# Small-head attention in eight groups of heads, GpSimd's remainders behind the scaled rows, and an output maximum by matmuls

## The edit

- In `small_head_attention` the work goes by eight groups of four heads of one batch element. Plain scores are one head and 128 queries a step, in banks 6 and 7; 16 of the 64 steps stand beside the stacking of the heads, the other 48 go two to a unit beside the first 24 units. Each group's maxima are split, turned, copied and moved by DMA on their own.
- The second half of the split of the queries goes from VectorE to GpSimd, and stacking uses four banks where it used two.
- Half of the output's turning and scaling (the first batch element) goes between the last units.
- In the expert layers of layers 1 to 3 and in layer 2's self-attention GpSimd waits until VectorE has written the normalised rows before it forms the first remainders; the router's root on GpSimd (layer 3) comes behind the first two remainders.
- The maximum over partitions of layer 3's output goes from a GpSimd reduction to a transposition, a VectorE reduction of one row and a matmul with ones.
- Layer 3's context values use PSUM bank 3 in place of bank 7.

```diff
@@ -984,9 +984,10 @@
                     cut(j, j % SLOTS)
             else:
                 norm.gpsimd(pool)
-                router.gpsimd(pool)
+                pool.wait_ge(norm.normed.sem, norm.normed.at(TT))
                 for j in range(2):
                     cut(j, j)
+                router.gpsimd(pool)
...
-        m_rest, m_parts = sb("m_rest", [P, TT, H]), sb("m_parts", [P, TT, 3, H], BF16)
-        m_turned = sb("m_turned", [3 * H, T], BF16)
+        m_rest, m_parts = sb("m_rest", [P, 2, 4]), sb("m_parts", [P, 2, 2, 3, 4], BF16)
+        m_turned = sb("m_turned", [12, 2, S], BF16)
...
-        PAIRS, FIRST = H, 8
-        STEPS = PAIRS + 2 * H
-        EACH = 3
-        LAST = (2 * H - FIRST) // EACH
-        between = {n: range(PAIRS + FIRST + EACH * n, PAIRS + FIRST + EACH * (n + 1)) for n in range(LAST)}
-
-        def plain_step(n):
-
-            if n < PAIRS:
-                return 0, n % 2, 2 * (n // 2), 2, 2 * (n % 2)
-            return 1, (n - PAIRS) // H, (n - PAIRS) % H, 1, 6 + n % 2
+
+        STEPS = 8 * GROUPS
+        AHEAD = 16
+        units = [(b, g, kt) for b in range(B) for g in range(G) for kt in range(KTILES)]
+        PLAIN_UNITS = (STEPS - AHEAD) // 2
+
+        def plain_step(p):
+
+            return p // 32, p % 2, 4 * (p // 8 % G) + p % 8 // 2, 6 + p % 2
...
+            if norm is not None:
                 norm.gpsimd(pool)
-                if beside is not None:
-                    beside.fill(pool)
-                    pool.wait_ge(q_split.sem, q_split.at(KT))
-                    beside.bias_l2_values(pool)
+            if beside is not None:
+                beside.fill(pool)
+            pool.wait_ge(q_split.sem, q_split.at(1))
+            split_parts(pool, nc.gpsimd, c.pool_own, qT[:, 1, :], [q_parts[:, i, 1, :] for i in range(3)],
+                        rest[:, 1, :]).then_inc(q_split.sem, 1)
+            if beside is not None:
+                beside.bias_l2_values(pool)
...
+        def out_bank(t):
+            return (6, 7, 0, 1)[t]
+
+        def m_bf(i):
+
+            return ps[0:12, 4 + i % 2, 256:384].bitcast(BF16)
 
         @block.sync
         def _(sp):
             if beside is not None:
                 beside.load(sp)
-            for b in range(B):
-                sp.wait_ge(m_kept.sem, m_kept.at(b + 1))
+            for i in range(GROUPS):
+                b, g = i // G, i % G
+                sp.wait_ge(m_kept.sem, m_kept.at(i + 1))
                 for part in range(3):
-                    sp.dma_start(q_stack[STACK + part:STACK + part + 1, :, b * S:(b + 1) * S],
-                                 m_turned[part * H:(part + 1) * H, b * S:(b + 1) * S]).then_inc(m_stacked[b].sem, 16)
+                    sp.dma_start(q_stack[STACK + part:STACK + part + 1, 4 * g:4 * g + 4, b * S:(b + 1) * S],
+                                 m_turned[4 * part:4 * part + 4, i % 2, :]).then_inc(m_stacked[i % 2].sem, 16)
...
             def stack(h):
                 pe.wait_ge(q_split.sem, q_split.at(h // 8 + 1))
-                if h >= 2:
-                    pe.wait_ge(q_kept.sem, q_kept.at(h - 1))
+                if h >= 4:
+                    pe.wait_ge(q_kept.sem, q_kept.at(h - 3))
                 for part in range(3):
-                    last = nc.tensor.matmul(ps[0:STACK, 4 + h % 2, :], c.stack_sel[:, h % 8, part, :],
+                    last = nc.tensor.matmul(ps[0:STACK, h % 4, :], c.stack_sel[:, h % 8, part, :],
                                             q_parts[:, part, h // 8, :], start=part == 0, stop=part == 2)
...
-            def plain_scores(n):
-                b, half, h0, heads, bank = plain_step(n)
-                if n < PAIRS:
-                    pe.wait_ge(q_kept.sem, q_kept.at(h0 + heads))
-                if n >= PAIRS:
-                    pe.wait_ge(m_kept.sem, m_kept.at(1))
-                if n >= 2 and n - PAIRS not in (0, 1):
-                    pe.wait_ge(maxed.sem, maxed.at(n - 1))
+            def plain_scores(p):
+                b, half, h, bank = plain_step(p)
+                if p < AHEAD:
+                    pe.wait_ge(q_kept.sem, q_kept.at(h + 1))
+                if p >= 2:
+                    pe.wait_ge(maxed.sem, maxed.at(p - 1))
...
-            def turn_maxima(b):
-                pe.wait_ge(m_split.sem, m_split.at(b + 1))
-                pe.wait_ge(maxed.sem, maxed.at((PAIRS, STEPS)[b]))
-                for t in (2 * b, 2 * b + 1):
-                    last = nc.tensor.transpose(m_bf[0:3 * H, (t % 2) * P:(t % 2 + 1) * P],
-                                               m_parts[:, t].rearrange("p a h -> p (a h)"), c.ident_bf[:])
+            def turn_maxima(i):
+                pe.wait_ge(m_split.sem, m_split.at(i + 1))
+                if i >= 2:
+                    pe.wait_ge(kept.sem, kept.at(i - 1))
+                for half in range(2):
+                    last = nc.tensor.transpose(m_bf(i)[:, half * P:(half + 1) * P],
+                                               m_parts[:, i % 2, half].rearrange("p a h -> p (a h)"), c.ident_bf[:])
                 last.then_inc(m_transposed.sem, 1)
 
             def turned_scores(n):
                 b, g, kt = units[n]
+                i = n // KTILES
                 if n < 2:
-                    pe.wait_ge(maxed.sem, maxed.at(PAIRS))
+                    pe.wait_ge(q_kept.sem, q_kept.at(H))
                 else:
                     pe.wait_ge(exped.sem, exped.at(n - 1))
-                if n % 16 == 0:
-                    pe.wait_ge(m_stacked[b].sem, m_stacked[b].at(48))
+                if kt == 0:
+                    pe.wait_ge(m_stacked[i % 2].sem, m_stacked[i % 2].at(48 * (i // 2 + 1)))
...
+                if kt == 0:
+                    pe.wait_ge(m_kept.sem, m_kept.at(n // KTILES + 1))
...
+            def turn_out(t):
+                pe.wait_ge(kept.sem, kept.at(G * (t // 2 + 1)))
+                for g in range(G):
+                    last = nc.tensor.transpose(ps[:, out_bank(t), g * P:(g + 1) * P], outT[:, g, t * P:(t + 1) * P],
+                                               c.ident[:])
+                last.then_inc(turned.sem, 1)
+
+            stack(0)
+            stack(1)
+            for p in range(AHEAD):
+                plain_scores(p)
+                if p + 2 < H:
+                    stack(p + 2)
+                if p == 10:
+                    turn_maxima(0)
             turned_scores(0)
             for n in range(len(units)):
-                plain = between.get(n, ())
                 if n + 1 < len(units):
                     turned_scores(n + 1)
-                for p in plain[0:1]:
-                    plain_scores(p)
+                if n < PLAIN_UNITS:
+                    plain_scores(AHEAD + 2 * n)
                 mix(n)
-                for p in plain[1:]:
-                    plain_scores(p)
-                if n == LAST:
-                    turn_maxima(1)
-                if beside is not None and n == 3 * LAST - 4:
+                if n < PLAIN_UNITS:
+                    plain_scores(AHEAD + 2 * n + 1)
+                if n % KTILES == 0 and n // KTILES + 1 < GROUPS:
+                    turn_maxima(n // KTILES + 1)
+                if beside is not None and n == PLAIN_UNITS + 2:
+                    pe.wait_ge(maxed.sem, maxed.at(STEPS))
                     beside.sum_means(pe)
-            for t in range(TT):
-                pe.wait_ge(kept.sem, kept.at(len(units) // KTILES))
-                for g in range(G):
-                    last = nc.tensor.transpose(ps[:, t, g * P:(g + 1) * P], outT[:, g, t * P:(t + 1) * P], c.ident[:])
-                last.then_inc(turned.sem, 1)
+                if n in (PLAIN_UNITS + 4, PLAIN_UNITS + 5):
+                    pe.wait_ge(maxed.sem, maxed.at(STEPS))
+                    if beside is not None:
+                        pe.wait_ge(beside.mean_ready.sem, beside.mean_ready.at(4))
+                    turn_out(n - PLAIN_UNITS - 4)
+            for t in (2, 3):
+                turn_out(t)
...
+            def keep_maxima(i):
+                act.wait_ge(m_transposed.sem, m_transposed.at(i + 1))
+                nc.scalar.copy(m_turned[:, i % 2, :], m_bf(i)).then_inc(m_kept.sem, 1)
             for h in range(H):
                 act.wait_ge(head_stacked.sem, head_stacked.at(h + 1))
-                nc.scalar.copy(q_stack[0:STACK, h, :], ps[0:STACK, 4 + h % 2, :]).then_inc(q_kept.sem, 1)
-
-            def keep_maxima(b):
-                act.wait_ge(m_transposed.sem, m_transposed.at(b + 1))
-                nc.scalar.copy(m_turned[:, b * S:(b + 1) * S], m_bf[0:3 * H, 0:S]).then_inc(m_kept.sem, 1)
-            keep_maxima(0)
+                nc.scalar.copy(q_stack[0:STACK, h, :], ps[0:STACK, h % 4, :]).then_inc(q_kept.sem, 1)
+                if h == 12:
+                    keep_maxima(0)
+
             for n, (b, g, kt) in enumerate(units):
                 _, nq = span(kt)
-                if n == LAST + 3:
-                    keep_maxima(1)
```

(133 more changed lines are left out.)

8 lines of the change are left out of this document (5 added, 3 removed).

## The program it belongs to

```python
# layer 1 (layer 3: 4 key heads for 16 query heads, no mask, quantised q, k, v and output)
scores = einsum('bhqd,bhkd->bhqk', qh, kh) / sqrt(16)
attn   = softmax(where(causal, scores, -10000.))
out    = einsum('bhqk,bhkd->bhqd', attn, vh)
# layer 3, each of its four projections
y     = einsum('bnd,od->bno', x, sign(w - mean(w))) + b
gamma = max(abs(y))
y     = clip(y * 127 / (gamma + 1e-5), -127 + 1e-5, 127 - 1e-5)
# before every stage
h = (x - mean(x)) / sqrt(var(x) + 1e-5)
```

## Baseline

| what | value |
|---|---|
| median of 3 runs | 929.46 us (927.97 to 929.95) |
| the profiled execution, its time | 930.0 us |
| its span in the trace | 928.2 us |
| TensorE busy | 783.2 us (84%) |
| VectorE busy | 542.2 us (58%) |
| ScalarE busy | 292.9 us (32%) |
| GpSimd busy | 241.3 us (26%) |
| granted clock, mean | 0.92 |
| chain that ended last, TensorE's share | 72% |
| the same, VectorE's share | 19% |

### Its profile

How to read it: one execution, slowest core, us unless ns; L and a number is a source line. 1 busy time by engine, 2 the same in 40 slices (tenths; PEclk the granted TensorE clock), 3 DMA queues, 4 the chain that set the end, 5 groups by cost and what they waited for, 6 DMA issues and landing times.

```text
span 928.2 us, 13128 instructions
## 1 busy us (share of the span) xinstructions
PE 783.2 (84%) x4554; PEld 583.9 (63%) x4583; DVE 542.2 (58%) x1158; ACT 292.9 (32%) x499; POOL 241.3 (26%) x142
## 2 busy tenths in 40 slices
PE   6898795899889999369999994899996779737997
PEld 3666685444578866258888883788884323325886
DVE  5677875873465561545656656555555875256555
ACT  1233230436533202133434322233320336513331
POOL 3504350100144225032223301245530000013451
PEclk9999998979989999779999998799997779956999
DMA  9601355000222002331111002132220000002210
GB/s 321 166 4 48 65 83 72 1 2 3 91 84 85 23 1 52 106 132 46 46 46 45 11 1 70 43 93 85 85 79 6 0 2 2 1 23 68 85 51 23
DMA packets 23115, 52.24 MB, mean 56 GB/s; under 512 B 3235, under 2 KB 7715, under 8 KB 23075
## 3 DMA queue, kind: packets, MB, share of 16 engines
q1 hardware_dynamic: 23075, 51.71, 20.2%
HBM read 49.01 MB, written 2.49 MB: 55 GB/s over the span
## 4 chain that ended last, share of the span: by engine, by line
PE 72%; DVE 19%; issue 3%; ACT 3%; POOL 2%; DMA 0%; DVEq 0%; ACTq 0%; POOLq 0%
PE ps L893 20%; PE ps L902 10%; PE ps L1279 3%; PE ps L1261 3%; PE ps L1818 3%; PE ps L1232 3%; PE ps L1781 3%; DVE l3x_top L1355 2%; PE ps L1807 2%; PE ps L1734 2%; PE ps L1216 2%; PE ps L1736 2%; PE ps L1735 2%; PE ps L352 2%; PE ps L1519 2%
## 5 line engine op out<-in xcount | busy, mean ns | idle before, releaser
L978 POOL TENSOR_TENSOR l2f_w_rest<-slots,l2f_w_top 128x768 fp32r<-128x768 f32 x25 | 52.5, 2104 | 65.7 <-ACT l2f_w_top L934 51.2
L1855 POOL TENSOR_TENSOR l2a_w_rest<-l2a_w,l2a_w_top 128x1536 fp32r<-128x1536 f32 (+1 forms) x16 | 38.0, 2375 | 116.5 <-ACT l2a_w_top L1882 115.8
L352 PE MATMUL ps<-ident,h 128*128 128x128 f32 x80 | 17.6, 386 | 58.2 <-DVE h L314 36.7
L352 PEld LDWEIGHTS ps<-ident,h 128*128 128x128 f32 x80 | 13.6, 203 | 61.2 <-DVE h L314 29.3
L893 PE MATMUL ps<-h_top,l2f_w_top 128*128 128x512 f32 x100 | 44.9, 449 | 0.0
L978 POOL TENSOR_TENSOR l0f_w_rest<-slots,l0f_w_top 128x768 fp32r<-128x768 f32 x16 | 32.1, 2016 | 47.7 <-ACT l0f_w_top L934 47.7
L1355 DVE TENSOR_REDUCE l3x_top<-ps 128x1 f32<-128x512 f32 (+1 forms) x48 | 39.1, 864 | 9.0 <-PE ps L1232 8.8
L978 POOL TENSOR_TENSOR l3f_w_rest<-slots,l3f_w_top 128x768 fp32r<-128x768 f32 x16 | 32.9, 2063 | 35.8 <-ACT l3f_w_top L934 32.1
L1023 DVE TENSOR_TENSOR l2f_acted<-l2f_acted,ps 128x512 f32<-128x512 f32 x25 | 17.2, 688 | 42.5 <-PE ps L893 42.5
L1355 DVE TENSOR_REDUCE l1x_top<-ps 128x1 f32<-128x384 f32 (+3 forms) x48 | 35.7, 776 | 10.7 <-PE ps L1236 10.4
L1967 DVE COPY l_kT<-ps 128x384 f32<-128x384 f32 x32 | 16.4, 553 | 42.3 <-PE ps L1793 42.3
(11 more groups left out here) (478 smaller groups left out, 2355.6 us busy)
## 6 DMA issues: line engine op xcount, KB each, us to landing
slots<-in_moe_w SPq DMA_DIRECT2D x55, 384.0 KB, 3.1
l2a_w<-in_l2a_w SPq DMA_DIRECT2D x8, 768.0 KB, 4.4
k_stack<-in_fp_w SPq DMA_DIRECT2D x8, 384.0 KB, 12.0
k_stack<-l0x_k_bounce SPq DMA_DIRECT2D x12, 256.0 KB
l2a_w<-in_l2a_w SPq DMA_DIRECT2D x8, 256.0 KB, 3.1
z<-in_fp_s SPq DMA_DIRECT2D x4, 384.0 KB
k_stack<-in_fp_s SPq DMA_DIRECT2D x4, 384.0 KB
l0x_k_bounce<-l0x_k_parts SPq DMA_DIRECT2D x3, 512.0 KB, 4.1
```

Source lines behind the costliest of these rows:

```text
L352: last = self.nc.tensor.transpose(self.c.ps[:, k, t * P:(t + 1) * P], piece, self.c.ident[:])
L978: nc.gpsimd.tensor_tensor(w_rest[:, slot, :], slots[:, slot, :], w_top[:, slot, :], ALU.subtract)\
L1855: nc.gpsimd.tensor_tensor(w_rest[:, slot, lo:hi], w[:, slot, lo:hi], w_top[:, slot, lo:hi], ALU.subtract).then_inc(cut.sem, 2)
```

## Measured

New time over old: 0.9883, so faster.

The changed kernel takes 918.74 us, the median of 4 runs (914.87 to 919.51), beside 928.73 us for the kernel before in the same rounds. The ratio is 0.9883 with a 95% interval of 0.9851 to 0.9914, so 10.9 us less by the ratio. The profiled execution took 919.44 us, with a span of 917.7 us and a mean granted clock of 0.932; before's took 930.0 us, with 928.2 us and 0.920.

A forecast was written before the change was run, and what follows sets the result against it. Layer 1's and 3's attention was taken to alternate between VectorE's maxima and TensorE. Gains of 7.5 + 4.5 + 4.5 + 0.3 + 1, put at about 17.5 us, gave 912 us, range 905 to 919.

The forecast's parts named there:

- layer 3's attention: Spreading the maxima over 24 units and moving half of the output's scaled pieces ahead gains about 7.5 us.
- the lead-in: Layer 3's attention: falls from some 31 us to 17.5, as 16 stackings with 16 steps, bound by TensorE.
- The 24 units with two plain steps: Layer 3's attention: 1.8 us a unit, with two steps and its share of the splitting of maxima.
- the last eight units: Layer 3's attention: 8 units at 1.2 us each, within 53 us for all units.
- The output behind the units: Layer 3's output, with half of its four scaled pieces moved ahead: 0.5 us shorter.
- the old units: Layer 3's attention in the kernel before: the units take 46.5 us, against 53 after the change.
- the rival: Attention: each group's maxima arrive late, stalling TensorE 2.5 us for each of fourteen groups; 935 us; chance of slower 0.03.
- Layer 1's attention: Same form as layer 3's, but ends behind ScalarE's signs of layer 3's weights: gains 4.5 us.
- GpSimd beside the normalised rows: Layer 2, two places on the chain: GpSimd's waiting gives back about 2.2 us each, 4.5 in all.
- the same move: Layer 3's expert layer, where the router's matmuls bound the start: GpSimd's waiting gains 0.3 us.
- The output's maximum by matmuls: Layer 3's output: costs some 0.6 us more than the reduction, but 1.64 us of issue goes: gains 1 us.
- That pause: The 1.64 us of issue before GpSimd's next root, behind layer 3's output, should go with the reduction.

The follow-up runs named there:

- its repeat: The changed kernel run once more, unchanged, in other executions: 917.48 us (917.32 to 918.52), a ratio of 0.9882.
- three variants: Changed kernel with one transfer for a group's maxima (914.71 us) or layer 3's split on VectorE (916.06); kernel before with the new attention alone (920.32).
- its variants: Changed kernel with one transfer in place of three for a group's maxima (914.71 us), or with layer 3's second half of the split on VectorE (916.06 us).

## Review

### Why the prediction was right, and which of its terms were not

The forecast was 912 us, between 905 and 919, by a sum of gains put at 17.5 us (its terms add up to 17.8); the kernel takes 918.7 us, a ratio of 0.9883 (0.9851 to 0.9914). The direction was right, and the time lies at the upper edge of the range. **The main cause of the gain is the one named: the maxima are spread, and GpSimd no longer runs beside the normalised rows.** With the new attention alone the kernel took 920.32 us, a ratio of 0.9922 (0.9897 to 0.9947); with the old attention and the rest of the change 924.91 us, 0.9951 (0.9931 to 0.9971); the product, 0.9874, is the whole within the intervals. By stages, the two attentions take 8.6 us less and the two stretches with layer 2's normalised rows 5.5 us less. The sum came out 7 us too large, and two things account for most of that: layer 3's attention gave 3.1 us where 7.5 were forecast, and 2.9 us were lost again in layer 1's expert layer, for which the forecast had no term.

1. **Layer 3's attention, forecast 7.5 us, measured 3.1.** A unit is the turned scores, exponentials and value mixing of four heads for one block of keys; a plain step gives the scores from which VectorE takes one head's row maxima for 128 queries; the lead-in is the time from the first stacking (the matmuls that bring a head's query parts under each other) to the first turned scores. The 24 units with two plain steps took 43.6 us from the first to the one behind the last; the forecast, 24 x 1.8 = 43.2, held. The lead-in took 19.4 us in place of 17.5. With the second half of the split of the queries on VectorE in place of GpSimd it took 17.66, so nearly all of that difference is GpSimd's pause (point 6). The step that failed is the last eight units, taken at 1.2 us each, 9.6 in all, as if TensorE stayed full there. They took 14.2 us. The timeline of the changed kernel shows two of the waits:

```profile
785.59 0.27 PE L1248 MATMUL ps<-ident_bf,l3x_m_parts 128*12 128x128 bf16 x2 [1.02 <-DVE l3x_outT L1411]
...
789.26 0.60 PE L1266 MATMUL ps<-l3x_q_stack,k_stack 99*128 99x256 bf16 x4 [1.11 <-DMA l3x_q_stack<-l3x_m_turned]
```

   The bracket is the idle time ahead and what ended it. TensorE waits 1.02 us for VectorE before it can turn the last group's maxima, and 1.11 us for their transfer. These are 2.1 of the 4.6 us that were missed; two turnings of the output stand among the same units, and the rest was not taken apart. A unit price read where TensorE was full was carried into a stretch where the last group's trip of maxima and the output's turnings come between.

   These misses sum to 6.9 us, more than the 4.4 that were missed in all, because two other terms were off the other way. The output behind the units became 1.25 us shorter where 0.5 were forecast, and the old units, put at 46.5 us (a figure that no row shows), took 48.4: in the kernel before they began at half clock, to which TensorE had fallen in the wait for the maxima (granted 0.50 from 749 to 762 us). Their first eight turned scores, before and after:

```profile
756.80 1.91 PE L1261 MATMUL ps<-l3x_q_stack,k_stack 99*128 99x256 bf16 x8
```

```profile
738.30 1.03 PE L1266 MATMUL ps<-l3x_q_stack,k_stack 99*128 99x256 bf16 x8 [0.56 <-DMA l3x_q_stack<-l3x_m_turned]
```

   The first three old units took 8.8 us, three later ones 6.4; less some 0.5 us for a first unit's own scores, the half clock cost about 2 us, an estimate from these rows. In the changed kernel the clock stays at 1.00 from the first unit to the last. So, by this estimate, a part of what the spread maxima gained here is the clock, for which the forecast had no term.

2. **The trip of the maxima was the rival, and it was real but small.** The forecast named as its risk that each group's maxima (split by VectorE, turned by TensorE, copied by ScalarE, moved by DMA) arrive late and stall TensorE by 2.5 us for each of fourteen groups, and gave 935 us for it; 14 x 2.5 = 35 us on 912 would be 947. In layer 3 the trip does close each group's chain, which repeats every 7.43 us, but TensorE's measured waits for the transfer between 738 and 790 us sum to 3.0, the longest 1.1. With the three transfers of a group made one, the period fell to 7.04 us, layer 3's attention by 3.7 us, and the ratio to 0.9843 (0.9813 to 0.9874). The Trainium skill, on the page "DMA: Bandwidth & Descriptors", section "Anatomy of one DMA — SWDGE (gpsimd) path", gives about 2 us as the fixed cost of a DMA on GpSimd's path. These transfers are issued by SyncE, which that figure does not cover; here 1.61 us pass from the last issue to the landing, behind 0.57 us for each further issue in the queue.

3. **Layer 1's attention, forecast 4.5 us, measured 5.5** (87.9 to 82.4 us). The form was right, and the discount for what follows there was a little too large. Here too the old units began at half clock, with 1.91 us for their first eight turned scores against 1.03 after the change; what that was worth was not taken apart.

4. **GpSimd beside the normalised rows, forecast 4.5 us for the two places, measured 3.2 + 2.3 = 5.5.** Four rows that took 4.29 us beside a GpSimd remainder take 1.14 us without it. In the expert layer a part is paid back: GpSimd now runs beside the remainder of the activations, which takes 1.46 us in place of 0.68. In layer 3's expert layer the same move paid nothing: the collision passed to the remainder on the router's path, and the stretch became 0.2 us longer where 0.3 us less was forecast.

```profile
823.04 3.57 POOL L978 TENSOR_TENSOR l3f_w_rest<-slots,l3f_w_top 128x768 fp32r<-128x768 f32 x2 [1.50 <-DVE h L314]
...
824.78 0.69 DVE L341 TENSOR_TENSOR h_rest<-ps,h_top 128x512 fp32r<-128x512 f32 x1
825.39 1.76 DVE L339 TENSOR_TENSOR h_rest<-hT,h_top 128x512 fp32r<-128x512 f32 x1
```

   In this timeline of the changed kernel both VectorE rows are 128 x 512. The one that reads `ps`, in PSUM, lies inside GpSimd's 3.57 us and takes 0.69 us. The one with both inputs in SBUF begins inside them, ends 0.5 us behind them, and takes 1.76 us, where it took 0.68 before. The Trainium skill, on the page "SBUF — State Buffer", section "Who interferes with whom", says that VectorE and GpSimd share a port pair, and that it is an exclusive lock. The trace agrees, 1.14 against 4.29 us and 0.69 against 1.76.

5. **The output's maximum by matmuls, forecast 1 us, measured 0.85.** The stretch from the output's matmuls to the variance became 0.7 us longer (0.6 forecast) and the 1.64 us ahead of the next root went.

6. **That pause was not removed but moved.** The forecast had the 1.64 us ahead of the next root go with the reduction. In both kernels a first TENSOR_TENSOR of GpSimd after a PARTITION_ALL_REDUCE comes some 7 us late with no wait that the trace shows. The first row below is of before, at layer 3's output, the second of the changed kernel, in layer 3's split:

```profile
831.81 1.05 POOL L280 TENSOR_TENSOR l3f_norm_rstd<-l3f_norm_var,minus_half 128x4 f32<-128x4 f32 x1 [7.50 <-issue]
```

```profile
726.72 1.15 POOL L1083 TENSOR_TENSOR z<-l3x_qT,l3x_q_parts 128x512 f32<-128x512 f32 x1 [7.28 <-issue]
```

   The change took the reduction out of the output, and gave GpSimd work straight behind another one. It cost TensorE a wait of 1.52 us at the ninth stacking. The Trainium skill, on the page "GPSIMD Engine Reference", section 2.1, says that the first call to a freshly loaded kernel pays for a load of about 6 us, with no visible instruction. The 7.3 and 7.5 us are of that order and longer; that this is their cause no run here showed.

7. **What no term held: 2.9 us in layer 1's expert layer.** From the router's scores to the next root the change takes 137.1 us, its repeat 136.8, before 134.2. The granted clock stays at half (1.2 of 2.4 GHz) for some 10.2 us there in place of 6.8, and falls a second time for some 3.4; 6.8 us more at half clock cost at most 3.4 us, so the 2.9 fit it in size. The kernel with the attention alone took 132.6 us over the same stretch, 1.6 of the difference at the stretch's end where its clock is 1.00 in place of 0.90, and the one with the other parts alone 134.2, each with some 6.8 us at half clock and no second fall. So it comes when the parts are joined, in all four traces of them, and in neither part alone. Ahead of it TensorE idles longest there: 3.38 us in these four, 2.28 to 2.96 in the other three. With the wait that the change gives GpSimd in this layer, its first remainder runs 0.57 us into VectorE's remainder of the activations, which takes 1.11 us in place of 0.70 and holds the router's scores back. Whether the longer idle time brings the longer half clock is not shown, since no run altered it by itself. A further 1.4 us in layer 0, which the change does not touch, came in part: 0.4 us in the repeat, 1.1 to 1.2 in three variants; why is open.

So the gains in the stages that were aimed at sum to 5.5 + 3.1 + 3.2 + 2.3 + 0.85 - 0.2 = 14.7 us of the 17.5 forecast. Layer 1's expert layer took 2.9 of them back, and layer 0 and the stages between another 1.3 together, which leaves the 10.5 us between the two traces.

### What to carry to other kernels

When one long phase is cut into groups so that two engines overlap, price the hand-over of each group as a chain (split, turn, copy, issues, landing) and compare it with the time of a group: here it was 7.43 us against 7.04, and one transfer in place of three gave those 0.4 us a group back. Price the last units by themselves: here they had no plain steps beside them and took 14.2 us in place of 9.6. When GpSimd is moved out of one VectorE instruction's way, look at which instruction comes next under it, and whether it is of a kind that was slowed here: TENSOR_SCALAR on rows in SBUF, or TENSOR_TENSOR with both inputs in SBUF.

### What the runs showed of the hardware that was not expected

- GpSimd's return from a PARTITION_ALL_REDUCE to a TENSOR_TENSOR took 6.8 to 7.5 us with no visible wait, in four kernels and a repeat, in layer 3's split or at its output; a CAST between them ran without such a pause. It is invisible while GpSimd idles anyway, and came onto the path as soon as work was given to it there.
- A VectorE TENSOR_TENSOR with two inputs in SBUF (128 x 512) that began while a GpSimd remainder ran ended 0.54 to 0.55 us behind the end of that one GpSimd instruction, in six places of four kernels, whether it had begun 0.15 or 1.22 us ahead of that end. So it took 0.70 to 1.76 us, and 0.68 with GpSimd idle. Four TENSOR_SCALAR instructions on rows in SBUF took 4.22 to 4.29 us beside GpSimd's remainder and 1.14 without it. One that reads PSUM took its 0.69 us in the middle of a GpSimd remainder. GpSimd's next remainder, where it began while that VectorE instruction was still on, took 2.25 to 2.27 us in place of 1.81.
- The half clock at the start of layer 1's expert layer lasted some 6.8 us in three kernels, behind 2.3 to 3.0 us in which TensorE idled, and some 10.2 us in the four traces of the joined change, its repeat and its variants, behind 3.4 us. With a second fall there, the stage took 2.9 us longer in a change that gained 10.9 in all.
